# Cross-attention in a decoder layer: values with a ones column per head, in place of added-up probabilities

## The diff under test

V is stored with 17 columns for each head, 16 of values and one of ones, and 16 more columns of ones at the end. One product for each head takes 32 of these columns (its own 17 and 15 that are not read later as its result) and the head's 56 columns of probabilities, so that row 16 of its block of 32 rows holds the denominator. That makes 16 products of 56 columns for a tile instead of 8 of 112. `ACC`, the additions on VectorE and the products with ones are gone, and so is the masked reading of the bank by ScalarE and VectorE. VectorE now copies the bank; a product with a 0/1 matrix spreads each denominator over the 32 rows of its head; the sums are read from that bank. The output then has four blocks of 128 rows (16 of each 32 in use, the others times zero rows of the padded Wo) instead of two, so the division and the projection work on 224 instead of 112 columns and on four blocks instead of two. The spreading stands in steps 7, 13 and 20, and at the end.

```diff
@@ -49,6 +49,9 @@
 XD = H // NH
+VH = XD + 1
+HB = NH // 4
+VW = NH * VH + 16
 QW = 4 * T
@@ -70,6 +73,7 @@
 RS_MAX = 0.3
+SPREAD_AT = (STEPS + 1, 2 * STEPS + 1, 3 * STEPS + 2)
@@ -92,7 +96,7 @@
         self.KX = [[sb(f"KX{part}{i}", [P, KT, CK], F32R) for i in range(EARLY_K)] for part in ("high", "low")]
-        self.V = [sb(f"V{i}", [TK, TPC, H]) for i in range(2)]
+        self.V = [sb(f"V{i}", [TK, TPC, VW]) for i in range(2)]
         self.loaded = [sem(f"ctx_in{i}") for i in range(2)]
@@ -103,7 +107,11 @@
             keys += [sb(f"KX{part}{i}", [P, KT, CK], F32R) for i in range(len(keys), K_RING)]
-        self.V += [sb(f"V{i}", [TK, TPC, H]) for i in range(len(self.V), V_RING)]
+        self.V += [sb(f"V{i}", [TK, TPC, VW]) for i in range(len(self.V), V_RING)]
+    def value_heads(self, j):
+        return self.V[j % V_RING][:, :, 0:NH * VH].rearrange("t i (h e) -> t i h e", h=NH)
@@ -164,7 +172,8 @@
             act.wait_ge(self.pv_done, p - 2 * V_RING + 1)
-        nc.scalar.activation(self.V[j % V_RING][:, 2 * m:2 * m + 2, :], v_bank[0:TK, 0:2 * H].rearrange("t (i h) -> t i h", i=2), ACT.Copy).then_inc(self.v_ready, 1)
+        nc.scalar.activation(self.value_heads(j)[:, 2 * m:2 * m + 2, :, 0:XD], v_bank[0:TK, 0:2 * H].rearrange("t (i h e) -> t i h e", i=2, h=NH),
+                             ACT.Copy).then_inc(self.v_ready, 1)
@@ -1041,14 +1049,12 @@
         PB = sb("PB", [TK, PB_RING, 2, KT, QW])
-        ACC = [sb(f"ACC{i}", [TK, KT, QW]) for i in range(2)]
-        exp_done, clipped, summed, den_done = (sem(s) for s in ("exp_done", "clipped", "summed", "den_done"))
-        OM, ODR = (sb(n, [P, 2 * KT, S]) for n in ("OM", "ODR"))
-        OR, DR = ODR[:, 0:KT, :], ODR[:, KT:2 * KT, :]
-        DE, RD_, CR = (sb(n, [P, KT, S]) for n in ("DE", "RD", "CR"))
-        CN = sb("CN", [P, KT, T])
+        exp_done, clipped, den_done = (sem(s) for s in ("exp_done", "clipped", "den_done"))
+        OS = sb("OS", [P, HB, S])
+        DE, RD_, CR = (sb(n, [P, HB, S]) for n in ("DE", "RD", "CR"))
+        CN = sb("CN", [P, HB, T])
         x_biased = sem("x_biased")
-        o_half, o_read, post, cn_ready, delta_done = (sem(s) for s in ("o_half", "o_read", "post", "cn_ready", "delta_done"))
+        o_read, post, share_ready, cn_ready, delta_done = (sem(s) for s in ("o_read", "post", "share_ready", "cn_ready", "delta_done"))
@@ -1102,22 +1108,14 @@
...
-        def group_columns(g):
-            m, c = divmod(g, 4)
-            return c // 2, slice((2 * m + c % 2) * T, (2 * m + c % 2 + 1) * T)
-        def output_by_head():
-            return bank[O_BANK][:, 0:2 * KT * T].rearrange("p (k h s) -> p k h s", k=2 * KT, h=2)
+        def head_columns(h):
+            m, rest = divmod(h, NH // KT)
+            half, at = divmod(rest, HPH)
+            return half, slice((m * HPH + at) * S, (m * HPH + at + 1) * S)
+        def by_block(b):
+            return b[:, 0:HB * S].rearrange("p (k s) -> p k s", k=HB)
@@ -1152,6 +1150,7 @@
                 sp.dma_start(WO[:, :, :], d["Wo"].rearrange("(k p) n -> p k n", p=P)).then_inc(small_in, 16)
+                sp.dma_start(SELECT[:, :], d["select"]).then_inc(select_in, 16)
                 for j in range(2, CHUNK_COUNT):
@@ -1175,7 +1174,9 @@
-                nc.gpsimd.memset(ONES[:, :], 1.0).then_inc(ones_ready, 1)
+                for i in range(V_RING):
+                    nc.gpsimd.memset(context.value_heads(i)[:, :, :, XD:VH], 1.0).then_inc(ones_ready, 1)
+                    nc.gpsimd.memset(context.V[i][:, :, NH * VH:VW], 1.0).then_inc(ones_ready, 1)
@@ -1184,7 +1185,7 @@
                 nc.gpsimd.tensor_scalar(BIA[:, :], AT[:, :], CLIP, -CLIP, ALU.mult, ALU.add).then_inc(mask_step, 1)
-                pool.wait_ge(queries.bias_in, 48)
+                pool.wait_ge(queries.bias_in, 32)
                 for q in range(SPLIT_LEAD - KT, SPLIT_LEAD):
@@ -1246,14 +1247,6 @@
-                def add_probabilities(probabilities, stop):
-                    for kt in range(KT):
-                        for c in range(4):
-                            half, columns = group_columns(kt * 4 + c)
-                            mm = nc.tensor.matmul(bank[O_BANK][c * 32:(c + 1) * 32, (KT + kt) * T:(KT + kt + 1) * T], ONES[:, :],
-                                                  probabilities[:, half, columns], start=False, stop=stop, skip_group_check=True)
-                    return mm
                 def values_product(n):
@@ -1263,30 +1256,32 @@
                         t = 2 * (n % 2) + i
-                        for kt in range(KT):
+                        for k in range(HB):
                             for c in range(4):
-                                half, columns = group_columns(kt * 4 + c)
-                                mm = nc.tensor.matmul(bank[O_BANK][c * 32:(c + 1) * 32, kt * T:(kt + 1) * T],
-                                                 context.V[n // 2 % V_RING][:, t, kt * P + c * 32:kt * P + (c + 1) * 32], PB[:, n % PB_RING, i, half, columns],
-                                                 start=(u == 0 and i == 0 and kt == 0), stop=(u == STEPS - 1 and i == 1), skip_group_check=True)
-                        if summed_by_tensor(b, u, i):
-                            mm = add_probabilities(PB[:, n % PB_RING, i, :, :], False)
+                                h = 4 * k + c
+                                half, columns = head_columns(h)
+                                mm = nc.tensor.matmul(bank[O_BANK][c * 32:(c + 1) * 32, k * S:(k + 1) * S],
+                                                 context.V[n // 2 % V_RING][:, t, h * VH:h * VH + 32], PB[:, n % PB_RING, i, half, columns],
+                                                 start=(u == 0 and i == 0 and k == 0), stop=(u == STEPS - 1 and i == 1), skip_group_check=True)
                     mm.then_inc(pv_done, 1)
-                def denominators(b):
-                    pe.wait_ge(summed, sums_after(b * STEPS + STEPS - 1))
-                    mm = add_probabilities(ACC[b % 2], True)
-                    mm.then_inc(den_done, 1)
+                def spread_sums(b):
+                    pe.wait_ge(o_read, b + 1)
+                    if b == 0:
+                        pe.wait_ge(select_in, 16)
+                        pe.wait_ge(q_read, PAIRS)
+                    else:
+                        pe.wait_ge(post, 3 * (b - 1) + 1)
+                    if b >= 2:
+                        pe.wait_ge(xb_ready, 1)
+                    nc.tensor.matmul(bank[D_BANK][:, 0:HB * S], SELECT[:, :], OS[:, :, :], start=True, stop=True).then_inc(den_done, 1)
...
                     pe.wait_ge(cn_ready, 2 * g + 2)
-                    pe.wait_ge(q_read, PAIRS)
-                    if g:
-                        pe.wait_ge(xb_ready, g)
-                    for kt in range(KT):
-                        mm = nc.tensor.matmul(bank[D_BANK][0:T, 0:H], CN[:, kt, :], WO[:, kt, :], start=(kt == 0), stop=(kt == KT - 1))
+                    pe.wait_ge(small_in, 16 * 6)
+                    for k in range(HB):
+                        mm = nc.tensor.matmul(bank[D_BANK][0:T, 0:H], CN[:, k, :], WO[:, k, :], start=(k == 0), stop=(k == HB - 1))
                     mm.then_inc(delta_done, 1)
@@ -1333,7 +1328,7 @@
-                pe.wait_ge(ones_ready, 1)
+                pe.wait_ge(ones_ready, 2 * V_RING)
                 turn_rows(0)
@@ -1345,19 +1340,19 @@
                         context.products(nc, pe, unit_at(n), bank[K_BANK], bank[V_BANK])
+                    if n in SPREAD_AT:
+                        spread_sums(SPREAD_AT.index(n))
+                    if n:
+                        values_product(n - 1)
                     if n == 2 * STEPS + 2:
                         project_delta(0)
-                    if n:
-                        values_product(n - 1)
-                        if n % STEPS == 0:
-                            denominators(n // STEPS - 1)
                     if n == 3 * STEPS:
...
                 values_product(ALL - 1)
-                denominators(B - 1)
+                spread_sums(B - 1)
                 project_delta(1)
@@ -1399,17 +1394,9 @@
                             act.wait_ge(pv_done, n - PB_RING + 1)
-                            act.wait_ge(summed, sums_after(n - PB_RING))
                         at = b * TILES + 2 * u + i
...
                                              scale=SCL[:, at:at + 1], bias=BIA[:, at:at + 1]).then_inc(exp_done, 1)
-                def first_heads(b):
-                    act.wait_ge(pv_done, (b + 1) * STEPS)
-                    act.wait_ge(den_done, b + 1)
-                    if b:
-                        act.wait_ge(o_read, b)
-                    nc.scalar.activation(OM[:, :, :], output_by_head()[:, :, 0, :], ACT.Copy, scale=D2[:, 0:1]).then_inc(o_half, 1)
@@ -1526,44 +1510,33 @@
-                def add_up(n):
-                    dve.wait_ge(clipped, n + 1)
-                    b, u = divmod(n, STEPS)
-                    acc = ACC[b % 2][:, :, :]
```

(72 more changed lines are left out.)

## What the kernel has to compute

```python
# x: (32, 56, 256) f32; context: (32, 1500, 256) f32; H = 256, NH = 16 heads, HD = 16
x = x + self_attention(layernorm(x))
x = x + cross_attention(layernorm(x), context, mask)
x = x + feed_forward(layernorm(x))          # float8 products, GELU gate

# cross_attention
q, k, v = hs @ Wq.T + bq, at @ Wk.T + bk, at @ Wv.T + bv      # split into 16 heads of 16
scores = clip(q @ k.T / 4, -50, 50)
scores = clip(where(attend, scores, -10000), -50, 50)
probs = softmax(scores)
probs = probs / (probs.sum(-1) + 1e-8)
delta = clip(residual_scale, 0, 0.3) * ((probs @ v) @ Wo.T + bo)
return layernorm(delta) * ln_gamma + ln_beta
```

## Baseline

| | us |
|---|---|
| time, median of 3 (lowest, highest) | 287.64 (287.21, 288.46) |
| profiled execution, its time | 287.79 |
| its span, slowest core | 286.0 |
| TensorE matmul busy | 228.8 |
| TensorE weight load busy | 196.1 |
| VectorE busy | 197.5 |
| ScalarE busy | 157.4 |
| GpSimd busy | 98.0 |

### Profiler output for the unedited kernel

How to read it: one execution, slowest core, us unless ns; L and a number is a source line. 1 busy time by engine, 2 the same in 40 slices (tenths; PEclk the granted TensorE clock), 3 DMA queues, 4 the chain that set the end, 5 groups by cost and what they waited for, 6 DMA issues and landing times. The chain is left out here.

```text
span 286.0 us, 6300 instructions; the slowest of 8 cores (281.2 to 286.0 us)
## 1 busy us (share of the span) xinstructions
PE 228.8 (80%) x2542; PEld 196.1 (69%) x2542; DVE 197.5 (69%) x326; ACT 157.4 (55%) x307; POOL 98.0 (34%) x96
## 2 busy tenths in 40 slices
PE   0799478999988987699999968999759889974333
PEld 0699355888877856588888757888649778872231
DVE  2002941689965325296999799997995999975854
ACT  2145523648855614567786851776706756684160
POOL 0025001377996313734524783425731120000000
PEclk9999959999999999989999995999968999997575
DMA  6989920500020203702132040403000000000000
GB/s 132 285 234 224 305 55 11 176 0 2 1 72 2 72 2 97 207 3 74 29 119 74 2 145 2 146 9 142 0 2 2 0 2 3 2 2 2 0 16 16
DMA packets 17998, 19.11 MB, mean 67 GB/s; under 512 B 8114, under 2 KB 16562, under 8 KB 17970
## 3 DMA queue, kind: packets, MB, share of 16 engines
q1 hardware_dynamic: 17970, 18.72, 23.1%
HBM read 18.48 MB, written 0.23 MB: 65 GB/s over the span
## 5 line engine op out<-in xcount | busy, mean ns | idle before, releaser
L1404 ACT ACTIVATE xa_PB<-banks,xa_BIA,xa_SCL 125x896 f32<-125x896 f32 x48 | 50.2, 1095 | 19.5 <-PE banks L1245 19.4
L126 POOL TENSOR_TENSOR all_CW<-all_CTX,all_CH 128x500 fp32r<-128x500 f32 x24 | 36.2, 1509 | 54.3 <-ACT all_CH L121 53.9
L1542 DVE TENSOR_TENSOR xa_ACC<-xa_ACC,xa_PB 125x896 f32<-125x896 f32 x35 | 45.2, 1293 | 0.7
L1527 DVE TENSOR_SCALAR xa_PB<-xa_PB 125x1792 f32<-125x1792 f32 x24 | 28.7, 1197 | 12.1 <-ACT xa_PB L1404 11.9
L142 PE MATMUL banks<-all_CH,all_WKhigh 128*128 128x500 f32 x48 | 22.5, 469 | 7.1 <-DVE all_KXlow L173 6.0
L151 PE MATMUL banks<-all_WVlow,all_CH 128*125 128x256 f32 x96 | 28.0, 292 | 0.0
L151 PE MATMUL banks<-all_WVhigh,all_CH 128*125 128x256 f32 x96 | 28.0, 292 | 0.0
L151 PE MATMUL banks<-all_WVhigh,all_CW 128*125 128x256 f32 x96 | 28.0, 291 | 0.0
L1245 PE MATMUL banks<-xa_QShigh,all_KXhigh 64*125 64x224 f32 x144 | 21.8, 299 | 2.5 <-POOL xa_QSlow L1174 1.9
L1199 POOL TENSOR_TENSOR xa_CF<-xa_HF,xa_CF 128x1024 bf16<-128x1024 fp8e4 x6 | 15.1, 2524 | 15.1 <-DVE xa_CF L1503 14.8
L1245 PE MATMUL banks<-xa_QShigh,all_KXlow 64*125 64x224 f32 x144 | 20.1, 276 | 0.0
(11 more groups left out here) (222 smaller groups left out, 605.3 us busy)
## 6 DMA issues: line engine op xcount, KB each, us to landing
all_CTX<-in_ctxT SPq DMA_DIRECT2D x12, 500.0 KB, 3.6
fw_QUT<-in_W_quT SPq DMA_DIRECT2D x4, 512.0 KB, 10.3
fw_QUT<-in_W_o SPq DMA_DIRECT2D x4, 512.0 KB, 9.0
xa_RAW<-in_w_gating SPq DMA_DIRECT2D x4, 512.0 KB, 4.3
xa_RAW<-in_w_linear SPq DMA_DIRECT2D x2, 512.0 KB, 5.8
fw_lent<-in_ku SPq DMA_DIRECT2D x1, 520.0 KB, 5.2
fw_lent<-in_W_qr SPq DMA_DIRECT2D x2, 256.0 KB, 8.3
fw_lent<-in_W_qr SPq DMA_DIRECT2D x4, 128.0 KB, 4.9
```

The source lines that it names most:

```text
L126: nc.gpsimd.tensor_tensor(self.CW[:, j % 2, kt, :], self.CTX[:, j % 2, kt, :], self.CH[:, j % 2, kt, :], ALU.subtract).then_inc(self.low, 1)
L1404: nc.scalar.activation(PB[:, n % PB_RING, i, :, :], banks[0:TK, 2 * i:2 * i + KT, 0:QW], ACT.Exp, scale=SCL[:, at:at + 1], bias=BIA[:, at: ...
L1527: nc.vector.tensor_scalar(e, e, E_HI, E_LO, ALU.min, ALU.max).then_inc(clipped, 1)
L1542: nc.vector.tensor_tensor(acc, before, PB[:, n % PB_RING, i, :, :], ALU.add).then_inc(summed, 1)
```

## A guess before measuring

VectorE was taken to set the pace, TensorE following closely. The terms, -11 us returned, +2.5 TensorE's work, +3 tail and +1 start, sum to -4.5 us: about 283 us, range 276 to 292.

## Measured

Faster: a run takes 3.3% less time than it did.

The changed kernel takes 278.11 us, the median of 4 runs (276.92 to 278.81), against 287.42 us for the kernel before in the same rounds: 0.9667 of it, 95% interval 0.962 to 0.9713, or 9.3 us less. The prediction said 283 us, so the direction was right and the size was not: the gain is twice the one forecast.

A forecast was written before the change was run, and what follows sets the result against it.

The forecast's parts named there:

- VectorE sets the pace: Between 148 and 208 us: VectorE, busy 27.72 and 28.32 us of each 30, limits the kernel, with TensorE following closely.
- its return: Over the whole cross-attention: 10 to 12 us of TensorE's idle time and reduced clock come back, entered as -11 us.
- TensorE's own work: In 24 steps: smaller, more numerous value products cost 6 us, dropped ones products give 3.5 us back; net +2.5 us.
- The rival that ended on the slower side: Value steps: 24 ns per record whatever its columns, 18 us more less 3.5, kernel near 291 us; chance of slower 0.33.
- The tail: At the end: longer reciprocal and projection, a selecting matmul and scaling pass, less a copy and ones product; net +3 us.
- The start: Ahead of TensorE's start: eight small fills add under 1 us, entered as +1 us.

## Review

### Why the prediction was right in direction and wrong in size

**The main cause.** The time fell because the additions of probabilities left VectorE. It was busy 122 of the 131.8 us between the clips of step 0 and step 23 (core 0), TensorE waited 12.8 us for it there, and its clock was reduced twice. With the additions gone, VectorE is busy 73.5 of 119 us and TensorE 115 of 119. When as many additions on idle tiles were put back into the changed kernel, with nobody waiting for them, it took 293.8 us in place of 278.1. When the additions and the waits for them were taken out of the kernel before, with its products with ones kept but reading constants, the same stretch took 116.8 us at the full clock:

| clip of step 0 to clip of step 23, us | length | TensorE busy | TensorE idle |
|---|---|---|---|
| kernel before (core 0) | 131.8 | 118.65 | 13.15 |
| kernel before without additions (core 6) | 116.8 | 115.2 | 1.55 |
| changed kernel (core 0) | 119.0 | 115.25 | 3.7 |
| changed kernel with the ones products put back (core 0) | 118.95 | 117.8 | 1.1 |

The first two rows have the same work on TensorE, so the additions cost 11.6 us of waiting and 3.4 us of clock.

**VectorE sets the pace: right; its return is the term that failed.** The prediction read this from VectorE's 94% busy time between 148 and 208 us. It found about 7 us of idle time of TensorE and 3.6 us of reduced clock in those 60 us and expected 10 to 12 us back over the whole cross-attention, which leaves almost nothing for the rest of it. Taking the additions away returned 15.0 us. More was to be had outside those 60 us: on the same core of the kernel before, the slowest, TensorE was idle another 3.0 us between 208 and 228 us, at a granted clock of 0.83. VectorE's passes for the division stood behind additions and weight passes, and TensorE waited for them 5.5 us at one place on core 0 and 4.8 us on core 6, where the wait ended at 210.2 us. Behind that wait the projection and the value products ran at the lower clock (0.51): a step of 32 records took 1.72 us there in place of 0.97.

**TensorE's own work: the net was right by luck.** The prediction charged 6 us for twice the number of value products and credited 3.5 us for the ones products that go, net +2.5. Measured by the second and third rows of the table, everything in the change but the additions costs 2.2 us in the steps. Both parts of the sum were wrong. The prediction took 24 ns for a record of 112 columns and guessed 16 ns for one of 56. From the start of a step's products to that of the next matmul, 32 of 112 columns take 0.90 us, 28 ns each, and 64 of 56 columns 0.93 us, 14.5 ns each: 0.03 x 24 = 0.7 us, not 6. The guess for the new record was close, the price of the old one too low. Splitting the products of the kernel before in two, with nothing else changed, left it at 287.5 and 288.7 us beside 287.1 to 288.0. The time went by columns, and the columns of the value products (896 for a tile) did not change. The credit was wrong in the other direction: with the ones products put back, the changed kernel took 277.9 us, the same. Their 2.6 us of TensorE's busy time took the place of waits. The 2.2 us have other parts than the prediction gave them. The second and fourth rows both have the ones products, and TensorE is busy 2.6 us more in the fourth: 0.7 for the split, 0.9 for the doubled projection in the steps (1.98 us in place of 1.12) and, as an estimate, most of the rest for the three products that spread the denominators (0.54 to 0.65 us each, partly overlapped). The prediction charged neither of the last two in the steps.

So on core 0 the sum is -15.0 + 2.2 + 3.9 + 0.7 = -8.2 us against -11 + 2.5 + 3 + 1 = -4.5: the return was taken 4.0 us too small, the tail 0.9 us too short, and each of the other two terms 0.3 us too large. The time of the kernel, which goes by the slowest core, fell by 9.3 us.

The rival that ended on the slower side, a fixed 24 ns for each record, is refuted by the trace of the changed kernel: 64 records lasted 0.99 us from the first start to the last end, and one lasts 0.214, so they start (0.99 - 0.214) / 63 = 12 ns apart. The Trainium skill, page "TensorE: Matmul & The Clock Gate", section "Wait — 56ns, not 53.3ns?", says that matmuls never start less than about 25 ns apart, however few their columns are. By that rule a step would take an estimated 64 x 25 ns = 1.6 us. The trace does not agree for products placed side by side in four column groups: 12 ns, each with its weight load.

**The tail: right in kind, a little low on most cores.** The forecast was +3 us for a division over twice the columns, a projection over four blocks and a product that spreads the denominators. On the slowest core the path from the last clip to the reading of the projection grew from 6.9 to 9.4 us, +2.6: the doubled projection is 1.7 us of it, the reciprocal 0.7. On core 0 the tail grew by 3.9 us, as its old projection had run at the full clock (1.13 us) and the new one did not (3.77).

**The start: not resolved.** Under 1 us was forecast for eight small fills. The first clip of core 0 came 0.7 us later, but the first clips of the eight cores of one run lie up to 3 us apart (119.7 to 122.6 us before, 120.3 to 123.3 after), and no run changed the fills alone.

### What to carry to other kernels

When one engine is 93% busy and the next one 90%, the second one's reduced clock and its waits are both prices of the first: add them over every stretch of the stage, and not only over the one looked at first, before giving the relief a size. Here small products side by side in column groups could be split by head at 0.03 us for each step, as their columns stayed the same in sum, which paid for a denominator without a separate pass. The work that such a layout moves into a serial tail, here 2.6 to 3.9 us, and into the steps, here 2.2 us, is taken off the 15.0 us gained; the first is read from the chain, the second from a run that makes only the other half of the change.

### What was not expected of the hardware

- Products of 32 output rows, four side by side, started 12 ns apart with 56 columns and (0.97 - 0.259) / 31 = 23 ns apart with 112 (one record of 112 columns lasts 0.259 us). One weight load of 32 columns stood before each.
- With VectorE's load gone, GpSimd's passes were shorter without being changed: the low part of the context took 1335 ns in place of 1509 on average, a weight pass 2161 in place of 2524. With the additions on idle tiles they were back at 1476 and 2520.
- A reciprocal of 224 columns on VectorE took 1553 ns and one of 112 took 853, whereas the other passes of the division went from about 270 to about 390 ns: 6.25 ns for each added column against about 1.1.
- 3.4 us of added ones products cost the changed kernel nothing in total, though TensorE was busy 97% of the stretch that holds them.
